# A transformer block on one core: key weights first at the entry, two load counters for keys and queries, and GpSimd's combine ahead of its gather

**Profile.** One profiled execution on the slowest core, in us unless ns is written; L12 is line 12 of the kernel. 1 busy time (PEld: TensorE's weight loads), 2 busy tenths in 40 slices (PEclk: granted clock), 3 DMA queues, 4 the chain that ended last, 5 costly groups with the idle time before them and its releaser, 6 DMA issues. The chain is left out here.

```text
span 1029.9 us, 19976 instructions
## 1 busy us (share of the span) xinstructions
PE 926.9 (90%) x6422; PEld 724.5 (70%) x6422; DVE 631.3 (61%) x1810; ACT 516.0 (50%) x981; POOL 341.8 (33%) x366
## 2 busy tenths in 40 slices
PE   1999999999999999788999999983599989998994
PEld 0876777777777756557999999973467767776764
DVE  4445566667666556674565555664447777878762
ACT  3455353543535332013565565641367777777771
POOL 1000102231404030353444444446454646464000
PEclk9999999999999999998999999996579999999986
DMA  8998011212111020185666766737425345534400
GB/s 248 104 229 313 23 42 32 74 47 58 63 42 65 20 82 1 39 307 165 208 208 212 222 203 208 210 101 191 82 67 124 99 97 132 132 97 87 99 4 20
DMA packets 104477, 122.54 MB, mean 119 GB/s; under 512 B 12369, under 2 KB 91761, under 8 KB 104417
## 3 DMA queue, kind: packets, MB, share of 16 engines
q1 hardware_dynamic: 87008, 94.95, 35.0%
q0 software_dynamic: 6144, 16.34, 5.2%
q10 hardware_dynamic: 11264, 10.49, 2.9%
HBM read 80.13 MB, written 42.05 MB: 119 GB/s over the span
## 5 line engine op out<-in xcount | busy, mean ns | idle before, releaser
L916 ACT ACTIVATE a_probs<-a_scores 128x1024 f32<-128x1024 f32 x64 | 65.5, 1025 | 119.5 <-PE a_pv L1063 98.0
L2108 ACT ACTIVATE area<-area,c_max_neg 128x256 f32<-128x256 f32 x256 | 116.8, 510 | 15.7 <-DVE c_max_neg L2010 12.9
L2010 DVE CUSTOM_DVE_ANT_0 area<-c_scores,rel_bias 128x256 f32<-128x256 f32 x256 | 97.1, 420 | 42.1 <-issue 13.0
L2247 PE MATMUL c_turn<-ident,area 128*128 128x128 f32 x512 | 88.8, 299 | 11.6 <-ACT area L2108 10.8
L726 DVE TENSOR_SCALAR a_probs<-a_probs 128x1024 f32<-128x1024 f32 x64 | 44.5, 695 | 81.7 <-ACT a_probs L916 80.8
L2247 PEld LDWEIGHTS c_turn<-ident,area 128*128 128x128 f32 x512 | 57.2, 147 | 40.4 <-issue 21.2
L1550 PE MATMUL m_h<-m_xeT_hi,m_w_hi 128*128 128x320 f32 x256 | 80.0, 313 | 2.8 <-DVE m_xeT_lo L1409 2.7
L1286 POOL TENSOR_TENSOR m_w_lo<-m_w,m_w_hi 128x512 fp32r<-128x512 f32 x32 | 41.3, 1291 | 116.9 <-ACT m_w_hi L1442 115.4
L1551 PE MATMUL m_h<-m_xeT_lo,m_w_hi 128*128 128x320 f32 x256 | 79.6, 311 | 0.0
L1552 PE MATMUL m_h<-m_xeT_hi,m_w_lo 128*128 128x320 f32 x256 | 79.6, 311 | 0.0
L2238 PE MATMUL c_scores<-c_kS,c_qS 64*128 64x256 f32 x256 | 66.4, 344 | 14.3 <-DMA c_qS<-scratch_parts 12.6
(11 more groups left out here) (299 smaller groups left out, 2532.6 us busy)
## 6 DMA issues: line engine op xcount, KB each, us to landing
m_w<-in_L_ffn_w SPq DMA_DIRECT2D x96, 256.0 KB, 3.8
scratch_xe<-area SPq DMA_DIRECT2D x40, 256.0 KB, 3.5
m_xe<-scratch_xe SPq DMA_DIRECT2D x32, 256.0 KB, 2.6
scratch_oe<-m_oe ACTq DMA_DIRECT2D x32, 256.0 KB, 4.1
c_kS<-scratch_parts SPq DMA_DIRECT2D x64, 128.0 KB, 4.7
c_qS<-scratch_parts SPq DMA_DIRECT2D x64, 64.0 KB, 2.1
scratch_rel<-a_oT SPq DMA_DIRECT2D x1, 4088.0 KB
a_spread_own<-scratch_rinv SPq DMA_DIRECT2D x14, 256.0 KB, 3.9
```

Of the source, the lines that this page charges most:

```text
L916: nc.scalar.activation(probs[:, g % 2], ps_scores[:, g % 2], ACT.Exp, scale=SC).then_inc(exp_ready, 1)
L2010: nc.vector.tensor_tensor_reduce(s_neg[:, h % 2, t, :], ps_scores[:, h % 2, t, :], rel_bias[:, h, (1 - t) * P:(1 - t) * P + S], 1.0, 3.0e3 ...
L2108: nc.scalar.activation(probs[:, h % 2, t, :], s_neg[:, h % 2, t, :], ACT.Exp, bias=max_neg[:, h % 2, t:t + 1], scale=-1.0).then_inc(probs_ ...
L2247: ins = nc.tensor.transpose(ps_turn[:, h % 2, tk, tq * P:(tq + 1) * P], probs[:, h % 2, tq, tk * P:(tk + 1) * P], ident[:])
```

**Timings so far.**

- time, median of 3 runs: 1033.59 us (1026.87 to 1036.09)
- profiled execution, own time: 1031.68 us
- span of its trace: 1029.9 us
- TensorE (PE) busy: 926.9 us, 90% of the span
- VectorE (DVE) busy: 631.3 us, 61%
- ScalarE (ACT) busy: 516.0 us, 50%
- GpSimd (POOL) busy: 341.8 us, 33%
- mean granted clock of TensorE: 0.955

**Task.**

```python
x = x + tanh(g_xattn[0]) * attn0(layernorm(x), ctx)   # 16 heads of 64, scores clipped to +-11, keys and values from ctx
x = x + tanh(g_ffn[0])   * moe(layernorm(x))          # 32 experts, 4 of each row, capacity 320, plus a shared expert
x = x + tanh(g_xattn[1]) * attn1(layernorm(x), ctx)   # 16 heads of 16, scores + rel_bias (a band of 65)
x = x + tanh(g_ffn[1])   * (layernorm(x) @ sign(W).T)

def attn0(latents, context):          # both have a layernorm with weight and bias first
    q = lat @ Wq; k, v = split(ctx @ Wkv)
    attn = softmax(clip(q @ k.T * 64 ** -0.5, -11, 11))
    return (attn @ v) @ Wo + bo

def moe(xf):                          # y of a row: its 4 experts' rows, each times its weight, and the shared expert
    h = silu(xe @ w1) * (xe @ w3)
    out = (h @ w2) * buf_w
    y = zeros.at[buf_tok].add(out)
    return y + silu(xf @ sw1) * (xf @ sw3) @ sw2
```

**Patch.** At the entry Wk is loaded first, and the matrices are split in pieces of 256 columns (keys, then queries) and 512 columns (values), mixed with the other work of ScalarE and VectorE; TensorE projects all keys, then all queries, then the values, and waits for the piece that a product needs. VectorE starts with the first batch's layernorm, and scales the output bias by the gate later. The table of the bias moves to another buffer and is stored after the third batch's load; the zeroing is split in two halves, in the slots of batches 1 and 2. One of the shared expert's products (`z11`) moves behind the last slot of the first attention. In the second attention the loads of keys and queries are counted by two semaphores: at a slot's end TensorE waits for the next batch's keys alone, and for the stacked queries ahead of the product that first needs them, in the middle of the slot. GpSimd combines the rows of batch b+2 ahead of the rest of its slot, and then issues the gather for batch b+3, where it gathered batch b+2 first and combined it at the slot's end.

```diff
@@ -486,7 +486,7 @@
                   (qT1[:].rearrange("p m s -> p (m s)"), probs[:].rearrange("p a b t s -> p (a b t s)"), v1[:].rearrange("p t h d -> p (t h d)"))]
-        relpad = oT_own[1][0:H1, 0:2, :].rearrange("p m s -> p (m s)")[:, 0:4 * P - 1]
+        relpad = spread_own[0:H1, 0:2, :].rearrange("p m s -> p (m s)")[:, 0:4 * P - 1]
         bo_row = prep[:, 2, :]
@@ -549,7 +549,7 @@
                      ("h10", 0, 3), ("h11", 0, 3), ("y0", -1, 4), ("j10", 0, 4), ("y1", -1, 5), ("j11", 0, 5), ("places", -2, 5),
-                     ("z10", 0, 6), ("z11", 0, 6), ("xf", -1, 6), ("logits", -1, 7))
+                     ("z10", 0, 6), ("xf", -1, 6), ("logits", -1, 7))
         HIDDEN = [n for n, _, _ in USES_LAST if n[0] in "hj"]
@@ -557,7 +557,12 @@
         HEAD = ("ctx", "lat")
-        FIRST = ("ctx", "lat", "q0", "k0", "q1", "k1", "q2", "k2", "q3", "k3", "v0", "v1", "v2", "v3")
+        FIRST = ("ctx", "lat", "k0", "k1", "k2", "k3", "q0", "q1", "q2", "q3", "v0", "v1", "v2", "v3")
+        PIECES = [(1, slice(256 * i, 256 * (i + 1))) for i in range(4)] + [(0, slice(256 * i, 256 * (i + 1))) for i in range(4)] \
+            + [(2, slice(512 * i, 512 * (i + 1))) for i in range(2)]
+        BETWEEN = ("z11",)
         LATE = ("r0", "r1", "r2", "r3", "y0", "y1")
@@ -566,7 +571,7 @@
         where = {}
-        for i, use in enumerate([(n, 0) for n in FIRST] + [u for b in range(B) for j in range(PAIRS) for u in uses_at(b, j)] + [(n, LAST) for n in LATE]):
+        for i, use in enumerate([(n, 0) for n in FIRST] + [u for b in range(B) for j in range(PAIRS) for u in uses_at(b, j)] + [(n, LAST) for n in BETWEEN + LATE]):
             where[use] = (i % 2, i // 2)
@@ -612,25 +617,30 @@
             sp.dma_start(rel_in[:], rel).then_inc(params_loaded, 16)
-            for n, w in enumerate((Wq, Wkv[:, 0:INNER], Wkv[:, INNER:2 * INNER])):
+            for n, w in ((1, Wkv[:, 0:INNER]), (0, Wq), (2, Wkv[:, INNER:2 * INNER])):
                 sp.dma_start(w_rows[n], w.rearrange("(c p) n -> p c n", p=P)).then_inc(w_loaded[n], 16)
...
             sp.dma_start(wo[:], Wo.rearrange("(j p) n -> p j n", p=P)).then_inc(wo_loaded, 16)
+            sp.wait_ge(cn_ready, T * 2)
+            load(2)
+            sp.wait_ge(tables_ready, 6)
+            sp.dma_start(scratch_rel, relpad.unsqueeze(1).to_broadcast([H1, P, 4 * P - 1])).then_inc(scratch_stored, 16)
             for w, rows in ((sw1, s1), (sw3, s3), (sw2, s2)):
                 sp.dma_start(rows, w.rearrange("(c p) n -> p c n", p=P)).then_inc(shared_loaded, 16)
-            sp.wait_ge(tables_ready, 6)
-            sp.dma_start(scratch_rel, relpad.unsqueeze(1).to_broadcast([H1, P, 4 * P - 1])).then_inc(scratch_stored, 16)
             for b in range(B):
-                if b + 2 < B:
+                if b and b + 2 < B:
                     sp.wait_ge(cn_ready, T * (b + 2))
...
                     sp.wait_ge(scratch_stored, 16)
-                    sp.wait_ge(consts_ready, 3)
-                    for j in range(ZERO_DMAS):
+                if b in (1, 2):
+                    if b == 1:
+                        sp.wait_ge(consts_ready, 3)
+                    for j in range((b - 1) * ZERO_DMAS // 2, b * ZERO_DMAS // 2):
                         rows = scratch_xe[j * P * ZR:(j + 1) * P * ZR, :]
@@ -835,26 +845,33 @@
+            def low_piece(i):
+                n, at = PIECES[i]
+                dve.wait_ge(w_hi, i + 1)
+                nc.vector.tensor_tensor(w2[n][1][:, :, at], w_rows[n][:, :, at], w2[n][0][:, :, at].bitcast(F32), ALU.subtract).then_inc(w_lo, 1)
             router.on_vector(dve)
...
             nc.vector.memset(ones_at[:, TWOS:2 * TWOS - 1], 0.0).then_inc(tables_ready, 1)
+            for step in range(4):
+                front(0, step)
+            low_piece(0)
+            take("ctx", 0)
+            low_piece(1)
+            take("lat", 0)
             dve.wait_ge(gates_ready, 1)
...
             dve.wait_ge(tables_ready, 4)
-            for step in range(4):
-                front(0, step)
-            take("ctx", 0)
-            take("lat", 0)
+            low_piece(2)
             nc.vector.memset(relpad, 0.0).then_inc(tables_ready, 1)
...
             nc.vector.tensor_scalar(relpad[:, lead:lead + WIDTH + 1], rel_in[:], -1.0, None, ALU.mult).then_inc(tables_ready, 1)
-            for n in range(3):
-                dve.wait_ge(w_hi, n + 1)
-                nc.vector.tensor_tensor(w2[n][1][:], w_rows[n], w2[n][0][:].bitcast(F32), ALU.subtract).then_inc(w_lo, 1)
+            for i in range(3, len(PIECES)):
+                low_piece(i)
             for step in range(4):
@@ -866,6 +883,8 @@
             reciprocals(LAST)
+            for name in BETWEEN:
+                take(name, LAST)
             with_bias(LAST)
@@ -918,8 +937,6 @@
                 o = oT_late[:, j - OWN, :] if j >= OWN else oT_own[b % 2][:, j, :]
-                if (b, j) == (1, 0):
-                    act.wait_ge(scratch_stored, 16)
                 nc.scalar.copy(o, pair_o).then_inc(o_out, 1)
@@ -940,13 +957,21 @@
             nc.scalar.copy(router.wgT, ps_work[:, 1, 0:C * E].rearrange("p (c e) -> p c e", c=C)).then_inc(router.wgT_ready, 1)
+            def high_piece(i):
+                n, at = PIECES[i]
+                act.wait_ge(w_loaded[n], 16)
+                nc.scalar.copy(w2[n][0][:, :, at], w_rows[n][:, :, at]).then_inc(w_hi, 1)
+            high_piece(0)
+            high_piece(1)
             take("ctx", 0)
             take("lat", 0)
-            for n in range(3):
-                act.wait_ge(w_loaded[n], 16)
-                nc.scalar.copy(w2[n][0][:], w_rows[n]).then_inc(w_hi, 1)
-            for name in FIRST[2:]:
+            for i in range(2, 6):
+                high_piece(i)
+            for i, name in enumerate(FIRST[2:]):
                 take(name, 0)
+                if 6 + i < len(PIECES):
+                    high_piece(6 + i)
             exp(0)
@@ -976,7 +1001,7 @@
                     if b == 0:
-                        pe.wait_ge(w_lo, {"q": 1, "k": 2}[name[0]])
+                        pe.wait_ge(w_lo, {"k": 1, "q": 5}[name[0]] + int(name[1]))
                     for i in range(2):
@@ -986,7 +1011,7 @@
                     if b == 0:
-                        pe.wait_ge(w_lo, 3)
+                        pe.wait_ge(w_lo, 9 + int(name[1]) % 2)
                     t, half = divmod(int(name[1]), 2)
@@ -1108,7 +1133,7 @@
             sums(LAST, TWOS - 1)
-            for name in LATE:
+            for name in BETWEEN + LATE:
                 use(name, LAST)
@@ -1677,6 +1702,8 @@
         stacks_in = sem("stacks_in")
+        late_in = env["shared_loaded"]
         ORDER = {"q": (0, 0, 1, 1), "k": (0, 1, 0, 1)}
@@ -1774,7 +1801,7 @@
                         at = 64 * h + DK * r
-                        sp.dma_start(stacked[name][p][at:at + DK, lo:M, :].bitcast(F32), rows).then_inc(stacks_in, 16)
+                        sp.dma_start(stacked[name][p][at:at + DK, lo:M, :].bitcast(F32), rows).then_inc(late_in if c0 else stacks_in, 16)
@@ -1867,21 +1894,18 @@
-            def slot(b, p, more, behind, brings):
+            def slot(b, p, more, behind, combines, gathers):
                 if more:
                     rstds(b + 1, 0)
-                if brings:
-                    gather(b + 2)
+                if combines:
+                    combine(b + 2, p)
+                if gathers:
+                    gather(b + 3)
                 if behind:
...
                     with_bias(b + 1, 1 - p)
-                if brings:
-                    if behind:
-                        pool.wait_ge(x3n_ready, T * b)
-                    combine(b + 2, p)
@@ -1890,13 +1914,14 @@
             combine(1, 1)
-            slot(0, 0, True, False, True)
+            gather(2)
+            slot(0, 0, True, False, True, True)
             with pool.Fori(0, B // 2 - 2) as i:
-                slot(2 * i + 1, 1, True, True, True)
-                slot(2 * i + 2, 0, True, True, True)
-            slot(B - 3, 1, True, True, True)
-            slot(B - 2, 0, True, True, False)
-            slot(B - 1, 1, False, True, False)
+                slot(2 * i + 1, 1, True, True, True, True)
+                slot(2 * i + 2, 0, True, True, True, True)
+            slot(B - 3, 1, True, True, True, False)
+            slot(B - 2, 0, True, True, False, False)
+            slot(B - 1, 1, False, True, False, False)
             rstds(B - 1, 1)
@@ -2277,13 +2302,16 @@
                             pe.wait_ge(bank_free[k], before[k])
+                    if h + 2 == H // 2:
+                        pe.wait_ge(late_in, 48 + 128 * (b + 1))
                     if h + 2 < H:
...
                             emptied("q0")
-                            pe.wait_ge(stacks_in, 256 * (b + 2))
+                            pe.wait_ge(stacks_in, 128 * (b + 2))
                         scores(b + 1, 1 - p, h + 2 - H)
@@ -2299,7 +2327,7 @@
-            pe.wait_ge(stacks_in, 384)
```

(1 more changed line is left out.)

**Forecast.** The prediction took TensorE, busy for 90% of the span, to bound the kernel. Its terms, 7 + 1.5 + 8 - 2 = 14.5 us, took 1033.59 us to about 1019 us, between 1010 and 1028.

**After the run.** The kernel now needs 0.84% less time.

The kernel takes 1024.5 us after the change (median of 17 runs, 1021.9 to 1025.53) against 1033.59 us before (1025.82 to 1038.82): a ratio of 0.9916, 95% interval 0.9897 to 0.9935, or some 9 us saved. The profiled execution has a span of 1023.4 us.

The account below looks back on a forecast made before the run.

Parts of the forecast that it names:

- the entry: Kernel's start: with 256-column pieces of Wk the first product starts near 18.8 instead of 24.92; 7 us saved, all passing on.
- a product moved behind the first attention: Behind the first attention's last slot: z11 fills part of TensorE's 2.8 us wait for the reciprocals; 1.5 us saved.
- a second counter for the loads of the stacked queries: Second attention: TensorE's six waits for stacked queries, 12.6 us, go; other waits on ScalarE's exponentials take some back; 8 us kept.
- GpSimd's new order: Second attention: a 7.73 us combine in a 6.16 us gap makes second standard deviations about 1.6 us late; 2 us charged.
- The premise that the change can only shorten TensorE's waits: Whole kernel: TensorE is busy for 90% of the span; the change moves work and adds none to any engine.
- The strongest way to the other side: Late standard deviations stop VectorE and TensorE some 3 us per slot, entry pieces wait for loads; 1040 us; slower by over 1%: 0.05.

**Why the prediction was right in direction and range, and wrong in its terms.**

The forecast was 1019 us between 1010 and 1028, made of 7 us for the entry, 1.5 us for a product moved behind the first attention, 8 us for a second counter for the loads of the stacked queries and a charge of 2 us for GpSimd's new order. The measured time is 1024.5 us, 9 us under before in place of 14.5: within 1% of it (0.84%), an outcome that the prediction gave a chance of 0.22, against 0.73 for more than 1%. That the time fell into the range is in part luck. Without GpSimd's new order the change saves 22 us, 5.6 us more than the 16.5 us forecast for those parts; with it, 11 us more are lost than were charged.

**GpSimd's order, charged with 2 us, costs 13 us: this is the main cause of the short result.** GpSimd now combines a batch's expert rows (multiplies and adds them) at the head of a slot of the second attention, between the two sets of reciprocal standard deviations that VectorE waits for. With the old order put back, and everything else as changed, the kernel takes 1009.4 us in place of 1024.5 (0.979 and 0.9916 of the kernel before, each in its own series, so 13 us), and in the traces six slots of the second attention take 198.5 us in place of 211.5. The new order alone, on the kernel before, makes it 19 us slower. The prediction saw that the combine does not fit into GpSimd's idle time and would make the second standard deviations 1.6 us late. In the kernel as changed they were not late: VectorE waited 1.5 us for them in the whole stage, as before. The premise that the change can only shorten TensorE's waits failed: five waits for the normalised x, 7.8 us in all, are new. The prediction left out that VectorE's normalisation of x, at the head of the slot, now runs while GpSimd combines. That pair of instructions took 0.72 to 0.94 us in a slot before and 4.8 to 5.3 us in five slots after, and each of the ten ended within 0.2 us of the end of one of GpSimd's instructions. With the combine's multiplication in eight short pieces a pair took 1.03 us, and the kernel 1018.2 us. So a normalisation waits until the GpSimd instruction that runs has ended. The Trainium skill ("SBUF — State Buffer", section "Who interferes with whom") says that VectorE in a mode that uses two ports, which copies and tensor-scalar operations can enter, and GpSimd exclude each other for a whole instruction; the trace agrees, with 5.24 us for a pair beside the long instructions against 1.03 us beside the short ones, though no run here shows the port itself.

**Late standard deviations, which the prediction did price, also cost more than it had.** They show where the standstill is taken away. When the combine was made to wait for the normalisation, the standstill vanished and the kernel still took 1026.8 us: the second standard deviations then came 3.2 us late in five slots, and VectorE and TensorE waited for them. Combine and gather take about 19 us of GpSimd, and before the change the second set began about 18 us after the first; the old order had the combine behind both. So the order itself costs, by a standstill or by lateness. Idle time is not all of the cost: of the 13.0 us lost in five slots 8.4 us were idle time and 4.6 us longer products, 3.6 us of these in two slots that ran in part at the lower clock (granted 0.95 over the slot, 1.00 in the others). That the waits brought the clock down is not shown.

**The second counter for the stacked queries was under-estimated.** Put at 8 us, since waits for ScalarE's exponentials would take a part of the 12.6 us back, it saved 11.8 us alone (ratio 0.989, 0.9845 to 0.9935). Those waits stayed at 10.8 us, and nothing took the gain back as long as GpSimd kept its order. That the waits for stacked queries would vanish was right.

**The entry was about right in size.** Put at 7 us, the first projection starts 8.8 us sooner (16.09 for 24.92), and 7.9 us of it reach the experts' stage; 4.5 us were left at the second attention in the profiled execution, whose experts' stage lasted 263.5 us, and 7.1 us in the one with GpSimd's old order, where it lasted 260.6. No kernel here changes that stage, so this is taken as its length from run to run; what decides it is not shown. That the lead passes on nearly whole goes with the move of the bias table's store behind the third batch's load, which the prediction did not name as a condition: with the entry alone, VectorE waited 7.68 us for that load, 4.7 us of the lead were gone behind it, and the kernel saved only 0.5 to 6.4 us. The order of the two was not tried by itself.

**The product of the shared expert that moved behind the first attention gave nothing that shows.** It was put at 1.5 us. The wait of 2.8 us for the reciprocals went, but the wait ahead of the next transposition grew from 1.3 to 2.5 us, and the lead over before was 8.4 us ahead of this place and 7.9 us behind it. It was not tried by itself.

The strongest way to the other side was that late standard deviations stop VectorE in each slot and the time ends at 1040 us. It had the right engine and the right slots and, at over 20 us, a size near the 19 us that the new order costs on the kernel before, but not the way, as VectorE stood still beside the combine and did not wait for late results. It did not win, because all the other parts together gave 22 us, the distance from 1031.6 us, the kernel before in the same series, to 1009.4 us.

**What to carry to other kernels.**

Before GpSimd's work is moved, look at which VectorE instructions will run beside it: an on-SBUF normalisation that takes 0.4 us by itself took up to 2.8 us here beside a GpSimd instruction of 3.6 us, and the profile shows that as a longer instruction and not as a wait. A wait that looks idle in the old order may be what keeps the two apart. Add up GpSimd's work between two results that others wait for; with no slack there, as here, a reorder may only choose who waits. And when a start is brought forward, look which later load is now needed sooner, and what stands ahead of it in its queue.

**What the runs showed of the hardware.**

VectorE's two normalisations grew from 0.73 to 5.24 us beside GpSimd's multiplication of 128x2048 and addition of 128x1024, and to 1.03 us beside multiplications of 128x256, while VectorE's bias instruction with scores in PSUM kept its 0.41 us. TensorE's granted clock fell to a mean of 0.95 in two slots in which it idled 2.8 us. In each of them it was 0.50 for a stretch (847.2 to 850.5, and 918.9 to 922.2) that began 1 to 2 us after the end of a wait for x of 1.6 to 1.7 us, while TensorE worked. It stayed at 1.00 in slots with 3.4 us of idle time and a wait for x of the same length; what decides that is left open.
